# Attention turns: the small columns read ahead of the rotation, and a weighted product issued ahead of the transposes

### What is the reference?

```python
# layer 1 attention (layer 0: plain rotary embedding and a causal mask)
kv = _ln(x, kvn_w, kvn_b) @ kv_w + kv_b
k, v = kv[0], kv[1]                                # after the split in heads
q = (_ln(x, qn_w, qn_b) @ q_w + q_b)
q = _rotary(q, x, rh_w, rh_b)                      # radius from x @ rh_w + rh_b
k = _rotary(k, x, rh_w, rh_b)
qn, kn = _ln(q, ln_w, ln_b), _ln(k, ln_w, ln_b)
scores = jnp.einsum('bhqd,bhkd->bhqk', qn, kn) / np.sqrt(HD)
attn = jax.nn.softmax(scores, axis=-1)
a = jnp.einsum('bhqk,bhkd->bhqd', attn, v)
out = a.transpose(0, 2, 1, 3).reshape(b, c, dims) @ out_w + out_b
# layer 1 feed-forward: router_logits = x @ gate_w, top 2 of 8 experts
```

### What does the change do?

There are three edits. In `projected` the small columns are read first and the rotation follows. On VectorE, in slot 1 of a turn with two incoming tiles, `projected(ins[0])` moves up to stand right behind the score maximum, ahead of the head sums, the head steps and the split of the earlier tile into high and low halves. On TensorE, in the same slot, the weighted product `weighted(s, 0)` is issued ahead of the transposes `x_turned(ins[1])`.

```diff
                 def projected(t):
-                    rotated(t)
                     if not causal:
                         radius(t)
+                    rotated(t)
...
                         if has(s + 1):
                             maxes(s + 1, 1)
+                        if two_in and not alone(s):
+                            projected(ins[0])
                         if not causal:
                             for t in late(s - 1):
                                 sums(t)
...
                         head_step(s, 2)
-                        if two_in or alone(s):
+                        if alone(s):
                             for t in ins[0:1]:
                                 projected(t)
                         head_step(s, 3)
...
                             for t in outs[0:1]:
                                 k_turned(t)
+                        if has(s):
+                            weighted(s, 0)
                         if two_in and not alone(s):
                             x_turned(ins[1])
-                        if has(s):
-                            weighted(s, 0)
```

### What does the profiler show before the change?

The page is one execution under the profiler, slowest core; times in us unless marked ns, Lnnn a source line. Parts: engine busy times, 40 slices in busy tenths (PEclk is TensorE's granted clock), DMA queues, the critical chain, the costliest instruction groups (busy, mean ns, idle before and its releaser), DMA issues. The chain is left out here.

```text
span 1095.3 us, 26530 instructions
## 1 busy us (share of the span) xinstructions
PE 926.9 (85%) x10691; PEld 605.5 (55%) x10692; DVE 668.0 (61%) x1652; ACT 388.0 (35%) x664; POOL 223.6 (20%) x233
## 2 busy tenths in 40 slices
PE   6378999999978997787989898989973799999990
PEld 4145666666653333365666565666653566666660
DVE  2467677676774678789687678686649122222225
ACT  1044455555422333343444344444313222222210
POOL 1012400100000012231121131221000344444430
PEclk9689999999997997899999899999995899999995
DMA  8120000000000000000000000000009111111218
GB/s 285 58 84 2 3 2 4 2 3 3 2 3 0 1 1 1 1 2 1 2 2 2 1 2 1 2 2 2 2 18 388 40 62 63 62 63 62 67 49 301
DMA packets 26817, 45.20 MB, mean 41 GB/s; under 512 B 6387, under 2 KB 16840, under 8 KB 26712
## 3 DMA queue, kind: packets, MB, share of 16 engines
q1 hardware_dynamic: 14268, 21.84, 5.8%
q0 software_dynamic: 4704, 12.85, 3.7%
q10 hardware_dynamic: 7740, 8.99, 2.4%
HBM read 31.23 MB, written 11.83 MB: 39 GB/s over the span
## 5 line engine op out<-in xcount | busy, mean ns | idle before, releaser
L700 DVE TENSOR_REDUCE nm<-s_ps 128x4 bf16<-128x220 f32 (+1 forms) x160 | 132.1, 842 | 77.8 <-PE s_ps L1067 77.7
L924 ACT ACTIVATE prob<-st_ps 128x660 f32<-128x660 f32 (+1 forms) x128 | 110.1, 860 | 192.8 <-PE st_ps L1098 192.8
L625 POOL TENSOR_TENSOR ru<-ru,rw 128x512 f32<-128x512 f32 x42 | 53.7, 1279 | 366.3 <-DVE rw L671 366.3
L1115 PE MATMUL ps_y<-prob,vblk 128*32 128x165 f32 (+2 forms) x1536 | 100.3, 290 | 2.0 <-DVE xT L708 1.1
L1115 PE MATMUL ps_y<-prob,ones_v 128*32 128x165 f32 (+2 forms) x1536 | 97.2, 284 | 0.0
L1006 PE MATMUL ps_qk<-w_qk,xT 128*128 128x512 f32 x168 | 88.8, 653 | 2.4 <-DVE rw L671 2.0
L704 DVE RECIPROCAL rec<-ps_y 128x165 f32<-128x165 f32 x64 | 75.9, 1186 | 14.8 <-PE ps_y L1115 14.8
L1115 PEld LDWEIGHTS ps_y<-prob,ones_v 128*32 128x32 f32 x1536 | 66.2, 111 | 11.0
L1115 PEld LDWEIGHTS ps_y<-prob,vblk 128*32 128x32 f32 x1536 | 56.3, 110 | 26.8 <-issue 8.3
L1572 POOL DMA_INDIRECT x_in<-x_rows,lane_row x49 | 47.8, 976 | 109.8 <-POOLq L1394 90.9
L1098 PE MATMUL st_ps<-nmT,sel 128*128 128x165 bf16 (+2 forms) x768 | 68.9, 226 | 0.0
(11 more groups left out here) (261 smaller groups left out, 1754.1 us busy)
## 6 DMA issues: line engine op xcount, KB each, us to landing
w<-in_w SPq DMA_DIRECT2D x16, 512.0 KB, 10.6
hx<-in_txt SPq DMA_DIRECT2D x1, 2688.0 KB, 15.6
yr<-y_rows SPq DMA_DIRECT2D x3, 768.0 KB, 9.9
yr<-y_rows ACTq DMA_DIRECT2D x3, 768.0 KB, 10.7
x_rows<-xhat_r ACTq DMA_DIRECT2D x2, 896.0 KB, 12.4
wide<-in_patches SPq DMA_DIRECT2D x3, 592.0 KB, 6.1
out<-yr SPq DMA_DIRECT2D x3, 384.0 KB, 7.9
out<-yr ACTq DMA_DIRECT2D x3, 384.0 KB, 6.6
```

What stands on the lines that cost most here:

```text
L625: nc.gpsimd.tensor_tensor(ru[t % NRU][:], ru[t % NRU][:], rw[t % 2][:], ALU.add).then_inc(roped, 1)
L700: nc.vector.tensor_reduce(y, x, AX.X, ALU.max, negate=True).then_inc(max_done, 1)
L924: nc.scalar.activation(prob[g % 2][:, :, 0:WE], st_ps[:, :, 0:WE], ACT.Exp, scale=HD ** -0.5).then_inc(exp_done, 1)
L1115: mm = nc.tensor.matmul(ps_y[r:r + 32, T * i + q0:T * i + q1], vblk[b % 2][:, c, u, :] if i == 0 else ones_v[:, :], prob[g % 2][:, j, o:o ...
```

### How fast was the old version?

| | before |
|---|---|
| median of three runs | 1096.41 us (1095.9 to 1099.11) |
| the profiled execution's own time | 1097.11 us |
| its span | 1095.3 us |
| PE busy | 926.9 us (85%) |
| DVE busy | 668.0 us (61%) |
| ACT busy | 388.0 us (35%) |
| POOL busy | 223.6 us (20%) |
| mean granted TensorE clock | 0.935 of full speed |
| `rotated`, two products of 128x512 (L668, L671) | 0.68 us each |
| `radius`, two small operations (L726, L728) | 0.15 and 0.22 us |
| the small product of `q_and_k` (L1012) | 0.51 us |

### What happened to the run time?

New time over old: 0.9865, so faster.

The changed kernel took 1082.13 us (median; 1080.23 to 1085.94) against 1097.44 us of the kernel before (1095.9 to 1099.11), timed beside it: a ratio of 0.9865, 95% interval 0.9831 to 0.9898, or 15.3 us less. The mean granted clock of TensorE is 0.935 in both.

What follows compares the result with a forecast made beforehand. VectorE, its work only reordered, was taken to limit the gain: 15.6 us in three turns plus 2 in the feed-forward stage, less perhaps 0.4 in each of four first-layer turns, 16 to 18 us gained: 1079 us, range 1072 to 1086.

Steps and rivals of the forecast that it cites:

- Where the gain stops: Second layer's two-tile turns: TensorE passes about 6 us earlier without waiting at the transposes; VectorE's reordered work limits the gain.
- The size of a turn: Second layer's three two-tile turns: about 5.6 us gained in the first, 5 in each other, 15.6 us in all.
- The two waits that the sum counted: VectorE, first two-tile turn of the second layer: 4.24 us idle before the next maximum and 1.40 us for the squares vanish.
- The slow pace behind the stall: TensorE's products after the transposes need not run at the slow pace, 1.86 us for half a weighted product.
- The step that missed: First layer: no such wait, so nothing expected, perhaps 0.4 us lost in each of four turns by the rotation preceding low halves.
- The feed-forward stage: Some 3 us of TensorE's waits of this kind lie in this stage; 2 us counted as gained.
- The way to a slower kernel: Rotation, behind gate product and small reads, paces 20 tiles: 17.6 us lost against 5.6 us gained, 1108 us; slower chance 0.02.

### Why was the prediction right in its sum, and where a step missed?

**The main cause.** In the three turns of the second layer that take in two tiles, TensorE no longer waits for VectorE's small reads: 15.3 us of waiting at the transposes went to nothing, TensorE delivers the next scores in time, and VectorE, whose work is only reordered, no longer stands idle for them. The length of these turns less VectorE's busy time fell from 26.6 to 9.2 us, and they became 17.96 us shorter (89.11 to 71.15 us). The kernel's median fell by 15.3 us. VectorE's move reaches nearly all of it: alone it gave 16.91 us in these turns, and the kernel took 1085.16 us where the kernel before took 1098.9 us. The swap on TensorE alone gave 3.60 to 9.98 us there and 3.6 us in the median; the read ahead of the rotation alone 2.30 us there. The gains don't add up: those two together, without the move, gave 13.50 us there and 1086.23 us.

**Where the gain stops.** The prediction said that TensorE would come free and VectorE would set the limit. That held: with the move alone TensorE still waited 4.48 us at the transposes and lost only 1.05 us of the full gain. In the changed kernel the trace marks no idle time of VectorE from the moved reads to the end of each of the three turns, while TensorE waits 1.28, 0.43 and 0.44 us for its maximum. VectorE still waits ahead of the moved reads, 3.2 and 3.6 us in the second and third of these turns.

**The size of a turn.** The 5.6 us forecast for the first turn and 5 us for each of the others, 15.6 us in all, came out as 6.32, 6.00 and 5.64 us. The two waits that the sum counted, 4.24 us before a maximum and 1.40 us before the squares' sums, went in full. What it left out is 0.47 us before the reciprocal in each turn, and in the two other turns the counted waits were 5.85 and 5.47 us, not 5.

**The slow pace behind the stall.** The prediction named the slow products that follow TensorE's stall, but gave them no term of their own. The swap on TensorE alone, traced twice with equal waits of 3.07 to 3.76 us, gave 9.98 us in the three turns with products at full speed in two of them (1.04 us for half a weighted product) and 3.60 us with the granted clock at 0.88 in all three (1.86 us). While the slow products run, the granted clock is 0.50 of full speed, the lower of TensorE's two levels, 1.2 in place of 2.4 GHz. The changed kernel has a granted clock of 1.00 in these turns. The Trainium skill, TensorE: Matmul & The Clock Gate, section "What's actually happening", says that hardware sets this clock by how busy TensorE has recently been; the slow products behind a wait agree with that, with 0.88 against 1.00.

**The step that missed: the first layer.** The prediction expected nothing there, or 0.4 us lost in each of four turns. It weighed only the rotation's place ahead of the low halves, not when the rotation's input arrives nor the turn behind. The layer lost 3.3 us: 1.24 us in the layer's turn 0, 1.57 us in the turn behind it, and 0.15 us in each of three others. In turn 0 VectorE also carries a norm of 14 tiles, and is the engine that TensorE waits for. Its rotation, moved ahead of work that was ready, waits for the projection, and a copy then falls beside an addition on GpSimd. VectorE's timeline of the changed kernel, and GpSimd's:

```profile
88.35 0.69 DVE L668 TENSOR_TENSOR ru<-ps_qk,cos_t 128x512 f32<-128x512 f32 x1 [1.27 <-PE ps_qk L1009]
...
90.27 1.26 DVE L682 COPY hl<-hl 128x512 f16<-128x512 f16 x1
```

```profile
89.72 1.65 POOL L625 TENSOR_TENSOR ru<-ru,rw 128x512 f32<-128x512 f32 x1 [5.52 <-DVE rw L671]
```

TensorE's wait at the end of that turn grew from 1.66 to 2.73 us, and the clock fell behind it: the next projection took 3.11 us in place of 1.98 us, and the next turn 18.09 us in place of 16.52 us. With VectorE's move alone that wait was 2.88 us and the next turn 18.09 us again. With the move kept to the second layer alone both went back (1.66 us and 16.53 us), and so did the part of turn 0 that holds the moved work (12.99 us, against 14.05 us with the move and 12.85 us before); that kernel took 1081.66 us. The 0.15 us of the other three turns appear in every kernel with TensorE's swap and in none without.

**The feed-forward stage.** The prediction counted 2 us of some 3 us of waiting; the trace gave 4.57 us, and over four traces with the read ahead of the rotation against four without it the stage is 3.8 us shorter on average. TensorE's waits for the small columns there were two of 1.32 us, 2.6 us together (0.53 us of the 3 us lay in a turn of the second layer), and fell to 0.47 us each. That is 1.7 us; the rest was not taken apart, and the granted clock in this stage, 0.86 to 0.91, moves from trace to trace.

**The way to a slower kernel.** The prediction's case for a loss was that the rotation, held behind the small product and reads, sets the pace for 20 tiles. It does not: the turns of the second layer between the three have the same length (203.17 us together, before and after).

**The time.** 1079 us was forecast and 1082.13 us measured, 15.3 us gained against 16 to 18 us. By the two traces, 16.1 us apart, the terms counted too small give 4.9 us more than forecast (2.4 us in the turns, 2.6 us in the feed-forward stage). Against that, 6.4 us were lost, of which the sum had 1.6 us at most: 3.3 us in the first layer, and 3.2 us in stretches where, as far as these traces tell, the order of work is not the cause. Of the latter, 1.07 us lie ahead of any reordered work, and 0.91 us in the routing and experts, which took 296.85 to 300.53 us over eight traces. The last 1.18 us lie in the first two turns of the second layer, where one projection took 3.79 us in place of 2.82 us behind an equal wait of 2.62 us, at a lower granted clock (0.90 against 0.93 over the first of them). That the sum came so close is in part luck: errors of 4.9 us one way and 5 to 6 us the other nearly cancelled.

### What carries over to other kernels?

When two engines work in program order, look at which operand frees a shared bank and read that one first: here two operations of 0.37 us together, placed behind 5 us of work that TensorE did not need yet, held up TensorE for 5 us. The gain ends where the other engine runs out of idle time, so read that engine's brackets too, all of them. The same move can cost time in a stage where the moved work isn't ready at its new place: check, for every turn that the code reaches, when its input arrives.

### What did the hardware show?

Waits of equal length did not have equal effect. With the swap on TensorE alone, behind 3.07 us of waiting TensorE kept its full pace in one execution (half a product in 1.04 us) and ran at half pace in another (1.86 us); in the kernel with the early read and TensorE's swap, but without VectorE's move, the granted clock behind two waits of 1.88 us was 1.00 over one turn and 0.93 over the other. One trace does not price such an edit: by one trace the swap on TensorE alone gave 9.98 us in three turns, by another 3.60 us, and by the median of ten executions the whole kernel gained 3.6 us.

Small operations on VectorE can be held until GpSimd's addition beside them ends. In the first of the three turns of the changed kernel this operation, 0.18 us in the same turn of the kernel before, took 1.19 us; VectorE's timeline and then GpSimd's:

```profile
520.18 1.19 DVE L749 SCALAR_TENSOR_TENSOR head_s<-head_s,hz 128x32 f32<-128x32 f32 x1
```

```profile
519.61 1.71 POOL L625 TENSOR_TENSOR ru<-ru,rw 128x512 f32<-128x512 f32 x1
```

It ends at 521.37 us, the addition at 521.32 us. The copy in the first layer's turn 0 shows the same, 1.26 us against 0.29 us, ending 0.16 us after the addition. The Trainium skill, SBUF — State Buffer, section "Who interferes with whom", says that VectorE and GpSimd share a pair of ports, that one of them blocks the other for a whole instruction, and that a VectorE operation with two inputs in SBUF, or a copy in a two-port mode, is of the kind that contends; the end times here agree. A reordering on VectorE therefore also changes what falls beside GpSimd's work: in the same turn the kernel before held another small operation, L755, for 1.24 us (it ended at 521.04 us, GpSimd's addition at 521.02 us), and after it took 0.16 us.
